# Windowed attention layers: maxima in the banks of scores and values, V's shifted copy in eight transfers

### What is the reference?

```python
def attn_layer(x, Wqkv, qs, ksc, Wo):          # HEADS = 16, DIM_HEAD = 64, WINDOW = 32
    q, k, v = (sh(t) for t in jnp.split(x @ Wqkv, 3, -1))
    q = l2norm(q) * qs
    k = l2norm(k) * ksc
    q = q * cos * scale + rotate_half(q) * sin * scale
    k = k * cos * inv + rotate_half(k) * sin * inv
    out = local_attention(q, k, v)             # softmax over the own window and the one before
    return out.transpose(0, 2, 1, 3).reshape(b, n, INNER) @ Wo

for i in range(DEPTH):                         # DEPTH = 6
    x = attn_layer(shift_tokens(x), ...) + x
    x = ffn_layer(shift_tokens(x), ...) + x
```

### What was edited?

The maxima leave the ring: `maximum` writes the first half of them to banks 6 and 7 (after the quotients of the position before) and the second to banks 4 and 5 (after its logarithms), with semaphores of their own, and `max_rows` waits for the reductions alone and moves ahead of slot 0. V's shifted copy is made in four pairs of transfers, each of two units of the eight, in place of one pair; each pair waits for the fill of V that it copies. All are issued at the same place in the DMA queue's list as before. Fills move between slots: on odd positions Y0 before the scores, V0 and V1 after them; K0 joins q0 behind the values; slot 2 stands ahead of the values. ScalarE squares the second half before it finds the inverse norms of the first, and VectorE sums the second squares before it adds the sine terms.

```diff
@@ late_names
             if yy:
-                names += {1: ['Y0'], 2: ['Y1']}.get(slot, [])
+                names += {5: ['Y0'], 2: ['Y1']}.get(slot, [])
             if a:
-                values_of = {0: {5: [0, 1], 1: [2, 3]}, 7: {}}.get(p, {5: [0], 1: [1]} if p % 2 else {5: [2], 1: [3]})
-                names += [f"V{f}" for f in values_of.get(slot, ())] + {2: ['K0'], 3: ['q0'], 4: ['K1', 'q1']}.get(slot, [])
+                values_of = {0: {5: [0, 1], 1: [2, 3]}, 7: {}}.get(p, {1: [0, 1]} if p % 2 else {5: [2], 1: [3]})
+                names += [f"V{f}" for f in values_of.get(slot, ())] + {3: ['K0', 'q0'], 4: ['K1', 'q1']}.get(slot, [])
             if ff:
-                names += {(3, 3): ['N0'], (3, 4): ['N1'], (5, 2): ['A0'], (5, 3): ['A1', 'A2'], (5, 4): ['A3'], (6, 1): ['A4'], (6, 2): ['A5'], (6, 3): ['Z0'], (6, 4): ['Z1'], (7, 5): ['X0'], (7, 2): ['X1'], (4, 1): ['G0', 'G1', 'G2', 'G3', 'G4', 'G5']}.get((p, slot), [])
+                names += {(3, 3): ['N0'], (3, 4): ['N1'], (5, 2): ['A0'], (5, 3): ['A1'], (5, 4): ['A2', 'A3'], (6, 1): ['A4'], (6, 3): ['A5', 'Z0'], (6, 4): ['Z1'], (7, 5): ['X0'], (7, 1): ['X1'], (4, 1): ['G0', 'G1', 'G2', 'G3', 'G4', 'G5']}.get((p, slot), [])
@@ fills_of
-            names += ["x0", "x1"] if bb else []
-            names += ["x2", "x3"] if bb else []
@@ sync
+                def shift(j, c):
+                    for lo, hi, at in ((32, 128, 0), (0, 32, 1)):
+                        first, end = 2 * c + at, min(2 * c + 2 + at, UNITS)
+                        sp.dma_start(V_early[j % 2][lo:hi, first:end, :], V[j % 2][(lo + 96) % 128:(lo + 96) % 128 + hi - lo, first - at:end - at, :]).then_inc(v_moved, 16)
...
-                            taken_apart(sp, l, b, p, "V3")
                             need_apart(sp, pv_full, it - 2)
-                            sp.dma_start(V_early[j % 2][32:128, :, :], V[j % 2][0:96, :, :]).then_inc(v_moved, 16)
-                            sp.dma_start(V_early[j % 2][0:32, 1:UNITS, :], V[j % 2][96:128, 0:UNITS - 1, :]).then_inc(v_moved, 16)
+                            made_here = [c for c in range(4) if (b, p, f"V{c}") in IN_LAYER]
+                            for c in range(4):
+                                if c == 0 or c in made_here:
+                                    taken_apart(sp, l, b, p, f"V{max(c, made_here[0])}")
+                                shift(j, c)
@@ tensor
                 def maximum(l, b, p, g):
                     r, par = item(l, b, p) - 1, (p + 1) % 2
+                    if isinstance(l, int) and l == 0 and (b, p, g) == (0, 1, 0):
+                        pe.wait_ge(set_low, 8)
                     need(pe, cast_done, r * 4 + (2 * g + 2))
-                    banks = [bank_for(l, b, p, f"x{2 * g + h}") for h in range(2)]
+                    need(pe, (o_done, ln_done)[g], r)
+                    banks = [PS[:, (6, 4)[g] + h, :] for h in range(2)]
...
-                    last.then_inc(full, 2)
+                    last.then_inc(max_full, 1)
...
-                        need(pe, v_moved, (r + 2) * 16)
+                        need(pe, v_moved, (r + 2) * 64)
...
                 def max_rows(l, b, p):
-                    need(pe, ln_done, item(l, b, p) - 1)
-                    for n in range(4):
-                        taken(pe, l, b, p, f"x{n}")
+                    need(pe, max_found, item(l, b, p) * 4)
@@ tensor, position
-                    late(l, b, p, 0)
                     if bb:
                         max_rows(l, b, p)
+                    late(l, b, p, 0)
                     late(l, b, p, 5)
                     if bb:
                         scores(l, b, p, r)
                     late(l, b, p, 1)
+                    late(l, b, p, 2)
                     if bb:
...
                         values(l, b, p, r)
-                    late(l, b, p, 2)
                     late(l, b, p, 3)
                     late(l, b, p, 4)
@@ scalar, position
                     if a:
                         raw_copy(l, b, p, 0)
+                    late(l, b, p, 0)
+                    if a:
                         raw_copy(l, b, p, 1)
                         square(l, b, p, 0)
                         raw_copy(l, b, p, 2)
                         raw_copy(l, b, p, 3)
-                    late(l, b, p, 0)
                     if bb:
                         rows_in(r)
                     if a:
+                        square(l, b, p, 1)
                         inverse_norm(l, b, p, 0)
-                        square(l, b, p, 1)
@@ vector
                 def maxima(l, b, p, g):
+                    need(dve, max_full, 2 * (item(l, b, p) - 1) + (g + 1))
                     for h in range(2):
-                        bank, bank_free = filled(dve, l, b, p, f"x{2 * g + h}")
                         at = 64 * h + QC + HALF * g
-                        nc.vector.tensor_reduce(max_parts[:, at:at + HALF].unsqueeze(2), bank[:, 0:KB * HALF].rearrange("p (c k) -> p c k", k=KB), AX.X, ALU.max,
-                                                negate=True).then_inc(bank_free, 1)
+                        nc.vector.tensor_reduce(max_parts[:, at:at + HALF].unsqueeze(2), PS[:, (6, 4)[g] + h, 0:KB * HALF].rearrange("p (c k) -> p c k", k=KB),
+                                                AX.X, ALU.max, negate=True).then_inc(max_found, 1)
@@ vector, position
+                    late(l, b, p, 0)
...
                         by_cosine(l, b, p, 2)
                         by_cosine(l, b, p, 3)
-                    late(l, b, p, 0)
+                        norms(l, b, p, 1)
+                    late(l, b, p, 5)
                     if a:
                         add_sine(l, b, p, 0)
-                        normalise(l, b, p, 0)
-                    late(l, b, p, 5)
                     late(l, b, p, 1)
                     if a:
-                        norms(l, b, p, 1)
+                        normalise(l, b, p, 0)
                         add_sine(l, b, p, 1)
                         normalise(l, b, p, 1)
                     late(l, b, p, 2)
```

More of the change, by code:

```diff
@@ L1275, in window_layers @@
         FF = [(0, 128), (128, 128), (256, INNER - 256)]
-        with stage("full", "free0", "free1", "free2", "free3", "max_turned", "rows_made", "wqk_in", "wqk_split", "wv_in", "wv_split", "wo_in", "scales_in", "tab_a_made", "tab_b_made",
+        with stage("full", "free0", "free1", "free2", "free3", "max_full", "max_found", "max_turned", "rows_made", "wqk_in", "wqk_split", "wv_in", "wv_split", "wo_in", "scales_in", "tab_a_made", "tab_b_made",
                    "st_full", "exp_done", "pv_full", "ln_done", "den_done", "o_done",
@@ L1281, in window_layers @@
                    "bases_in", "loaded", "zeroed", "consts_made", "set_stat", "set_lnv", "set_rs", "set_normed", "set_turned", "set_high", "set_low", "summed", "stored") as (
-                block, full, free0, free1, free2, free3, max_turned, rows_made, wqk_in, wqk_split, wv_in, wv_split, wo_in, scales_in, tab_a_made, tab_b_made,
+                block, full, free0, free1, free2, free3, max_full, max_found, max_turned, rows_made, wqk_in, wqk_split, wv_in, wv_split, wo_in, scales_in, tab_a_made, tab_b_made,
                 st_full, exp_done, pv_full, ln_done, den_done, o_done,
```

### Where does the old version spend its time?

The page is one execution under the profiler, slowest core; times in us unless marked ns, Lnnn a source line. Parts: engine busy times, 40 slices in busy tenths (PEclk is TensorE's granted clock), DMA queues, the critical chain, the costliest instruction groups (busy, mean ns, idle before and its releaser), DMA issues. The chain is left out here.

```text
span 5825.6 us, 215489 instructions
## 1 busy us (share of the span) xinstructions
PE 4827.3 (83%) x90306; PEld 3628.3 (62%) x90306; DVE 4201.3 (72%) x6116; ACT 3581.2 (61%) x5848; POOL 2549.2 (44%) x2473
## 2 busy tenths in 40 slices
PE   8997996788878788888887899788888888888887
PEld 3334442677767677776776433677777677777776
DVE  7876655777777677777775787777777777777775
ACT  5784654565656566666655578565666656666655
POOL 1101100555555555555554110565555555555553
PEclk8997997899999999999998899899999999999999
DMA  0000000211111111111111000111111111111111
GB/s 13 2 2 6 2 3 8 56 38 44 42 37 45 41 39 42 40 46 37 38 49 27 4 2 2 55 39 44 41 38 48 39 38 42 43 42 38 43 45 32
DMA packets 145026, 187.80 MB, mean 32 GB/s; under 512 B 36501, under 2 KB 125873, under 8 KB 134809
## 3 DMA queue, kind: packets, MB, share of 16 engines
q1 hardware_dynamic: 144024, 173.57, 11.2%
HBM read 68.26 MB, written 1.05 MB: 12 GB/s over the span
## 5 line engine op out<-in xcount | busy, mean ns | idle before, releaser
L1754 POOL TENSOR_TENSOR cross<-raw,tab_b 128x512 f32<-128x512 f32 x768 | 1150.9, 1523 | 248.6 <-ACT raw L1628 245.5
L740 DVE TENSOR_REDUCE arena<-PS 128x1 f32<-128x512 f32 (+3 forms) x1408 | 828.4, 646 | 218.8 <-PE PS L553 132.6
L691 ACT ACTIVATE arena<-PS 128x1024 f32<-128x1024 f32 (+1 forms) x704 | 668.7, 968 | 201.5 <-PE PS L576 126.1
L1760 POOL CAST kT_b<-kT 128x512 bf16<-128x512 f32 x384 | 236.8, 617 | 1248.5 <-ACT kT L1681 1248.5
L1865 DVE TENSOR_TENSOR rot<-rot,inv_norm 128x1024 f32<-128x1024 f32 x384 | 653.2, 1701 | 164.1 <-ACT inv_norm L1644 151.7
L1628 ACT COPY raw<-PS 128x512 f32<-128x512 f32 x768 | 444.6, 594 | 467.6 <-PE PS L1485 434.1
L1842 DVE TENSOR_TENSOR rot<-PS,tab_a 128x512 f32<-128x512 f32 x768 | 504.5, 685 | 269.6 <-ACT raw L1628 186.9
L1432 PE MATMUL PS<-qT,kT 64*64 64x32 f32 x24576 | 439.2, 223 | 193.8 <-issue 193.5
L1858 DVE TENSOR_TENSOR rot<-rot,cross 128x1024 f32<-128x1024 f32 x384 | 537.2, 1399 | 44.2 <-POOL cross L1754 31.1
L1485 PE MATMUL PS<-w_qk_high,x_high 128*128 128x256 f32 x1536 | 490.9, 320 | 86.9 <-ACT kT L1681 30.6
L1432 PEld LDWEIGHTS PS<-qT,kT 64*64 64x64 f32 x24576 | 411.9, 139 | 204.6 <-issue 204.2
(11 more groups left out here) (259 smaller groups left out, 11946.1 us busy)
## 6 DMA issues: line engine op xcount, KB each, us to landing
V_early<-V SPq DMA_DIRECT2D x96, 768.0 KB, 5.7
w_qk<-in_w_pairs SPq DMA_DIRECT2D x196, 128.0 KB, 2.1
V_early<-V SPq DMA_DIRECT2D x96, 224.0 KB, 5.9
w_v<-in_w_pairs SPq DMA_DIRECT2D x100, 128.0 KB, 2.2
w_o<-in_w_out_pairs SPq DMA_DIRECT2D x192, 64.0 KB, 1.8
xs<-staged SPq DMA_DIRECT2D x24, 224.0 KB, 2.5
w<-in_L_ffn_W SPq DMA_DIRECT2D x12, 341.0 KB
q_parts<-max_rows SPq DMA_DIRECT2D x192, 2.0 KB
```

The costliest lines, as they stand in the source:

```text
L691: nc.scalar.activation(PT[u % 6].rearrange("p (a n) -> p a n", a=2)[:, :, first_q:512], PS[:, 2 * (u % 2):2 * (u % 2) + 2, first_q:512], A ...
L740: nc.vector.tensor_reduce(maxima[:, 2 * m + h, qt, kh:kh + 1], bank[:, 0:keys_of(qt, kh)], AX.X, ALU.max).then_inc(bank_free, 1)
L1754: nc.gpsimd.tensor_tensor(dst[:, :, :, o:o + 32], src[:, :, :, other:other + 32], tab[:, :, o:o + 32].unsqueeze(2).broadcast_to([128, 8, 2 ...
```

### What were the times without the change?

| what | value |
|---|---|
| median time | 5846.18 us |
| profiled execution, its own time | 5827.37 us |
| its span | 5825.6 us |
| PE busy | 4827.3 us (83%) |
| DVE busy | 4201.3 us (72%) |
| ACT busy | 3581.2 us (61%) |
| POOL busy | 2549.2 us (44%) |
| mean granted clock of TensorE | 0.922 |
| V_early<-V, 768.0 KB, x96: issue to landing | 5.7 us |
| V_early<-V, 224.0 KB, x96: issue to landing | 5.9 us |

### Faster or slower?

Faster: a run takes 3.8% less time than it did.

| | before | after |
|---|---|---|
| median time | 5844.28 us (4 runs) | 5625.02 us (4 runs, 5601.37 to 5640.73) |
| ratio | 1 | 0.9622, 95% interval 0.9586 to 0.9659 |
| span of the profiled execution | 5825.6 us | 5638.9 us |
| mean granted clock of TensorE | 0.922 | 0.933 |
| PE waits in the windowed stages, all of them added up | 786 us | 630 us |

The kernel is 219 us faster where 100 us were forecast. The waits fall by 156 us and the busy time by 24 us; together that is 180 of the 187 us between the two profiled spans. The profiled execution of the kernel after is the slowest of its four runs, 5640.73 us.

The account below looks back on a forecast made before the run. TensorE was taken to set the pace of the windowed layers, busy 19.77 of 24 us. From 5846 us, 60 for the bank wait and 40 for the issue stops were subtracted: 5746 us, between 5590 and 5850.

Parts of the forecast that it names:

- The scores stop for "issue" because instructions load late behind the large copy: Score matmuls in the windowed layers: eight smaller transfers save 0.4 of 2.3 us per stop, 96 times, 40 us.
- The copy lands about 4 us later, which costs nothing: V's shifted copy: lands later by about 4 us, is needed 11 us after its issue, so no cost counted.
- The moved norms and outputs mostly fill the same gaps: New order of steps in the windowed layers: moved work mostly fills the same gaps, nothing counted.
- The wait for a ring bank: Second half of the maxima: wait gone, transpose still waits for VectorE; 0.3 of 1.2 us kept, 192 times, 60 us.
- If it gets slower: Maxima wait for quotients and logarithms, TensorE again at the transpose: 0.4 us more each position, 5920 us; slower 0.17.

### Why was the forecast right in direction and too small?

The main cause of the 219 us is that V's shifted copy is cut into eight transfers, together with the new order of the steps: TensorE's scores no longer stand still until the copy is nearly through. With only the large copy put back, the changed kernel was 0.9947 of the kernel before in place of 0.9622: 190 of some 221 us went with it. With only the old order put back it was 0.9904, and 165 us went. With only the maxima put back into the ring of PSUM banks it was 0.9697, and 44 us went. The stops of the scores near a copy, 136.9 us before and 38.9 us after, were 151.9 us with the large copy back and 109.9 us with the old order back.

The gain in the order in which it can be added up, by ratios to the kernel before: copy alone 1.22% (71 us), the new order on top 1.81% (106 us), the other banks last 0.75% (44 us); together 3.78%. The parts need each other, and so the shares depend on which part is added first: what each brings when it is added last, 190, 165 and 44 us, comes to more than the whole, and on the old kernel the banks alone cost 1.23% (72 us). The order alone was not tried. These are differences of ratios that were measured in separate comparisons, each with an interval of 0.2 to 0.4% to either side; against those, 0.75% for the banks is the least sure of the three.

Step by step:

- *The scores stop for "issue" because instructions load late behind the large copy, and smaller transfers shorten that.* The mechanism fits: with the copy alone changed, the stops near it fell from 136.9 to 52.8 us, those without a copy stayed (56.6 and 60.3 us), and the instruction packet before the end of a stop started with 55% of the copy's bytes still to start in place of 2%. This is the term that was mis-sized. I counted 0.4 us saved per copy, 40 us in all; the stops fell by 98 us in the changed kernel, 1.0 us per copy, and all that hangs on the copy there is 190 us.
- What the term left out is the clock. A stop is paid for twice: after one of 4.48 us the granted clock was 0.50, the lower of the two levels, 1.2 GHz, and sixteen output matmuls took 3.78 us; in the position of the kernel after, behind a stop of 0.40 us, they took 1.95 us at a granted clock of 1.00. Over the whole run these matmuls fell from 457.4 to 387.0 us. With the large copy put back in the changed kernel, PE was busy 61 us longer with the same instructions.
- *The copy lands about 4 us later, which costs nothing.* This step failed too. Its last packet ended 1.2 us later, not 4 (7.2 us after the first issue in the median with the copy alone cut, 6.0 us before), and with the old order of the fills that did cost something: there values waited 44.9 us for it, 9.7 us before. In the changed kernel it is 2.2 us. I judged it by one position in which values began 11 us after the copy's issue; over all copies the median is 10.4 us before, 9.0 us with the copy alone cut, whose shorter stops bring the values forward, and 9.6 us in the changed kernel, whose order puts Y0 ahead of the scores and V0, V1 and Y1 between scores and values.
- *The moved norms and outputs mostly fill the same gaps; nothing is counted for the new order.* This step failed. With the copy cut the new order is worth 106 us, and with the banks changed too 165 us. In the first case it ends the wait for V_early (44.9 to 1.5 us), and PE's busy time falls by 59 us, the granted clock rising from 0.929 to 0.940; in the second the stops near a copy fall from 109.9 to 38.9 us, and the scores start 3.1 us after the copy's first issue in the median, 2.0 us with the old order. Which of the moved steps does that wasn't tried and stays open.
- *The wait for a ring bank, 224.5 us in the whole run, mostly moves to the transpose, which needs VectorE's reductions; 60 us are kept.* In the finished kernel 44 us are, and there 156.6 us of waiting stand before the transpose and 41.1 us for the casts. That the size came near is in part luck: compared with the ring put back, all waits fell by 87 us, and PE's busy time rose by 61 us at a lower clock.
- *If it gets slower, then because TensorE waits for quotients and logarithms and again at the transpose.* The banks alone did make the kernel slower, but not by that: the waits in sum stayed as they were, 786 and 782 us. The stops before the scores grew from 193.5 to 286.0 us, and the granted clock fell to 0.907. The scores then start 2.0 us after the copy's first issue in the median, 2.3 us before, and so run into it earlier. That this is the reason is only argued: with banks and order changed they start 3.0 us after it, later than before, and yet stop for 151.9 us near the large copy. With the cut copy the same banks cost about nothing.

The Trainium skill (DMA: Bandwidth & Descriptors, section "Queues, rings and completion order") says that a DMA engine takes the queues that have work in turn, and drains a whole packet, typically some 9 to 17 descriptors, from one before it switches. What the profile calls a packet is here a single run: the large copy is 96 of 8 KB and 32 of 7 KB, so 8 for each of 16 engines as an estimate. By that, an instruction load may have to wait for all that an engine holds of one transfer, and comes in between two transfers. The trace agrees in direction: before a stop of 1 us and more ended, the instruction packet started with 2% of the copy's bytes still to start when it was one pair of transfers (in the median; in 8 of 45 stops it was 11 to 25%), with 55% when it was eight, and with 66% when it was cut by partitions, whose stops fell to 72.3 us with runs as large as before. When a load was asked for can't be seen in the trace, so it is not shown that this is what holds it there.

### What carries over to other kernels?

Where a dense run of small matmuls stops for "issue", look at which transfers are under way at that moment, and compare positions with and without them: the difference (here 136.9 - 56.6 = 80 us) says about what smaller transfers can give (here 84 us with the copy alone cut), and the slow clock after the stop comes on top. Cut a large copy between on-chip buffers into pieces, but see that its later landing is still covered by work placed before its user. A freed resource (here a PSUM bank) is only worth what the next wait on the same path leaves, so try it together with the order that it allows. And take each part out of the finished kernel in turn: here the new order, for which nothing had been counted, was worth nearly as much as the copy.

### What did the runs show of the hardware?

TensorE's clock after a stop was the surprise. Two stretches in the windows view (start:end, us, busy time and count of each engine, granted clock, DMA share, GB/s): first the kernel before, behind a stop of 4.48 us, then the kernel after, behind one of 1.99 us.

```profile
4034.50:4038.20 3.70, 3.70 (x18) 3.70 (x18) 0.00 (x0) 1.02 (x1) 0.00 (x0) 0.50 0.01 2
```

```profile
2005.30:2015.30 10.00, 9.97 (x209) 7.63 (x209) 4.92 (x5) 2.43 (x5) 0.00 (x0) 0.50 0.05 16
```

In both the granted clock is at the lower level while TensorE is busy almost without a gap, in the second for 10 us after a stop of 2 us. Not every stop of that length is followed by it: in the kernel before, the stretch from 2066 to 2090 us, with a stop of 1.95 us in it, has a granted clock of 1.00. So the sum of the stops understates their price. The two levels agree with the Trainium skill (TensorE: Matmul & The Clock Gate, Part 1), which gives 1.2 and 2.4 GHz.

Two rows of the view of groups by line show where the price was paid (busy us, mean ns | idle before it), before and after, for the outputs that follow the scores on odd positions:

```profile
L1503 PE MATMUL PS<-w_o,oT 128*128 128x128 f32 x3072 | 457.4, 310 | 13.1 <-DVE oT L1869 7.0 <-issue 6.2
```

```profile
L1509 PE MATMUL PS<-w_o,oT 128*128 128x128 f32 x3072 | 387.0, 280 | 7.7 <-DVE oT L1876 7.0
```

The same 3072 matmuls take 280 ns in the mean instead of 310.

How such a stop ends is regular. In the kernel before, the instruction queue moves 736 packets of 16 KB, and a stop of 1 us and more in the scores ends 2.6 us in the median after one of them starts, in the 45 stops near a copy as in the 29 elsewhere. Near the large copy the packet starts only after TensorE has stopped in 28 of 45; with the copy alone cut, in none of 27.
